# Weight and residual loads issued by GpSimd, masks on VectorE, and seven places for the first tiles of x

**Trace summary.** The page is one execution under the profiler, slowest core; times in us unless marked ns, Lnnn a source line. Parts: engine busy times, 40 slices in busy tenths (PEclk is TensorE's granted clock), DMA queues, the critical chain, the costliest instruction groups (busy, mean ns, idle before and its releaser), DMA issues.

```text
span 3977.0 us, 71844 instructions; the slowest of 8 cores (3916.4 to 3977.0 us)
## 1 busy us (share of the span) xinstructions
PE 3771.1 (95%) x19788; PEld 1786.8 (45%) x19788; DVE 2693.0 (68%) x3612; ACT 2285.3 (57%) x2254; POOL 728.9 (18%) x1316
## 2 busy tenths in 40 slices
PE   6999999999887889999999999999999999999998
PEld 3445444444443334444444444444444444444443
DVE  4676666646765556666766677777767788887781
ACT  5565555534543455555545666666646677777770
POOL 3445445401221110001111110001101011001110
PEclk9999999999999999999999999999999999999999
DMA  8445454365655974435555634445555644443546
GB/s 227 140 158 165 159 170 154 130 204 196 158 138 147 254 223 117 108 103 144 155 153 171 198 112 122 112 137 154 156 144 166 190 123 120 119 126 106 153 147 190
DMA packets 230014, 611.37 MB, mean 154 GB/s; under 512 B 35072, under 2 KB 35072, under 8 KB 216448
## 3 DMA queue, kind: packets, MB, share of 16 engines
q1 hardware_dynamic: 206784, 533.36, 47.0%
q0 software_dynamic: 22848, 73.42, 5.6%
HBM read 537.34 MB, written 73.53 MB: 154 GB/s over the span
## 4 chain that ended last, share of the span: by engine, by line
PE 70%; DMA 11%; DVE 6%; issue 5%; POOL 4%; ACT 2%; DVEq 0%; SPq 0%; POOLq 0%; ACTq 0%
PE P L1385 25%; PE P L1416 12%; PE P L1477 10%; PE P L1496 10%; PE P L1400 4%; PE P L1432 3%; PE P L1355 2%; DMA r_scr<-r 2%; DMA rb<-r_scr 2%; PE P L1346 2%; DVE st L1001 2%; POOL yb L913 2%; DMA cst<-r_scr 1%; DMA kt_scr<-kout 1%; DMA outT<-res 1%
## 5 line engine op out<-in xcount | busy, mean ns | idle before, releaser
L1385 PE MATMUL P<-xnT,wbf 128*128 128x512 bf16 x5632 | 1377.1, 381 | 40.3 <-DVE aa L1071 20.7
L1308 ACT ACTIVATE pb<-P,ccol 128x1024 bf16<-128x1024 f32 x832 | 908.5, 1112 | 363.4 <-PE P L1477 257.4
L1177 DVE TENSOR_TENSOR acc<-acc,pb 128x1024 f32<-128x1024 f32 x720 | 883.0, 1226 | 141.0 <-DVE acc L1177 61.3
L1385 PEld LDWEIGHTS P<-xnT,wbf 128*128 128x128 bf16 x5632 | 540.5, 98 | 638.5 <-issue 66.9
L1271 ACT ACTIVATE wbf<-raw,n 128x2048 bf16<-128x2048 uint8 (+1 forms) x304 | 538.7, 1774 | 296.7 <-PE P L1416 141.5
L1496 PE MATMUL P<-pb,kvb 128*128 128x512 bf16 (+14 forms) x2560 | 663.6, 341 | 45.7 <-DVE feat L1205 40.9
L1416 PE MATMUL P<-guT,wbf 128*128 128x512 bf16 x2816 | 693.8, 383 | 4.7 <-DVE guT L1081 3.6
L1477 PE MATMUL P<-qT,kvb 128*128 128x512 bf16 (+7 forms) x2560 | 668.6, 343 | 29.1 <-ACT pb L1308 20.8
L965 POOL TENSOR_TENSOR pb<-pb,mask_bf 128x128 bf16<-128x128 bf16 x512 | 289.2, 568 | 1624.3 <-ACT pb L1308 1075.6
L1311 ACT ACTIVATE pb<-P,ccol 128x896 bf16<-128x896 f32 (+6 forms) x448 | 303.4, 684 | 362.9 <-PE P L1477 282.3
L1180 DVE TENSOR_TENSOR acc<-acc,pb 128x896 f32<-128x896 f32 (+6 forms) x448 | 316.9, 707 | 207.3 <-POOL pb L965 173.7
(11 more groups left out here) (96 smaller groups left out, 2596.4 us busy)
## 6 DMA issues: line engine op xcount, KB each, us to landing
raw<-wgu SPq DMA_DIRECT2D x176, 512.0 KB, 4.5
kvb<-kt_scr SPq DMA_DIRECT2D x320, 256.0 KB, 3.6
kvb<-v_scr SPq DMA_DIRECT2D x320, 256.0 KB, 4.4
xb<-x_perm SPq DMA_DIRECT2D x64, 1024.0 KB, 6.2
raw<-wd SPq DMA_DIRECT2D x128, 352.0 KB, 4.3
wbf<-wq_scr SPq DMA_DIRECT2D x48, 512.0 KB, 5.7
wbf<-wo_scr SPq DMA_DIRECT2D x48, 512.0 KB, 5.4
raw<-wq_t SPq DMA_DIRECT2D x16, 1024.0 KB, 9.1
```

Source lines behind the costliest of these rows:

```text
L1177: e.tensor_tensor(out=acc[:], in0=acc[:], in1=pb[n % 4][:], op=ALU.add).then_inc(s_acc, 1)
L1308: e.activation(out=pb[n % 4][:], in_=SB[n % 2], func=AF.Exp, scale=EXPS, bias=ccol[q % 2][:, h:h + 1]).then_inc(s_e, 1)
L1385: gmm = e.matmul(out=BK[b], lhsT=wbf[it % 3][:, wo_ + dt * 128:wo_ + (dt + 1) * 128], rhs=xnT3[:, dt, :], start=(dt == 0), stop=(dt == 15))
```

**Starting point.**

| what | value |
|---|---|
| median of 3 runs | 4083.24 us |
| lowest and highest run | 3978.28 and 4393.58 us |
| profiled execution | 3979.02 us |
| its span, slowest core | 3977.0 us |
| spans of the 8 cores | 3916.4 to 3977.0 us |
| TensorE busy (matmul) | 3771.1 us, 95% |
| VectorE busy | 2693.0 us, 68% |
| ScalarE busy | 2285.3 us, 57% |
| GpSimd busy | 728.9 us, 18% |
| DMA moved | 611.37 MB, 154 GB/s |
| share of the hardware DMA queue, of the software DMA queue | 47.0%, 5.6% |

**Task.**

```python
# x: (2, 8192, 2048)
xn = layernorm(x)
q = rope(xn @ Wq + bq)          # 16 heads of 128
k = rope(xn @ Wk + bk)          # 4 key heads of 128
v = xn @ Wv + bv                # 4 value heads
attn = softmax(causal(q @ k.T / sqrt(128))) @ v @ Wo + bo
gate = silu(xn @ ((wq_gate - 128) * s_gate).T)      # 2048 -> 5632, 8 bit weights
up = xn @ ((wq_up - 128) * s_up).T
ffn = (gate * up) @ ((wq_down - 128) * s_down).T    # 5632 -> 2048
return x + attn + ffn
```

**Change tried.** Behind the key stage the weight items (`w`) and all residual loads (`res`) are issued by GpSimd and no longer by SyncE. The weight items that GpSimd issues have semaphores of their own. The 512 masks run on VectorE and no longer on GpSimd. The first seven tiles of x have seven places, three of them in memory that is used for something else later: two in `guT`, one in the value staging; two VectorE jobs wait until those places have been read. From the seventh tile on three places are used in turn. Ten gate and up pieces, not twelve, stand ahead of the first key product, and the planned times of the first jobs, the order of the first loads, and that of the key and value weight loads are changed.

```diff
@@ -23,7 +23,7 @@
 LN_EPS = 1e-5
 RSQRT_MAGIC = float(0x5F3759DF - 0x400000)
 
-NPRE = 12
+NPRE = 10
 NPOST = 16
 QR = 18
 QF = 20
...
@@ -67,12 +67,19 @@
 
 
 
-FIRST_STAT = [6.5, 12.7, 16.3, 20.0, 25.0, 33.5, 39.0, 47.0]
-FIRST_NORM = [13.5, 20.2, 24.4, 28.4, 32.4, 38.5, 45.0, 52.0]
+FIRST_STAT = [7.9, 13.3, 16.9, 21.0, 25.0, 31.0, 36.0, 40.5]
+FIRST_NORM = [13.5, 20.2, 22.9, 27.0, 33.0, 38.5, 44.0, 48.5]
 FIRST_T = [16.5, 22.5, 26.7, 30.7]
-FIRST_LOADS = [("x", 0), ("cst", 0), ("x", 1), ("x", 2), ("x", 3), ("w", 0), ("w", 1), ("x", 4),
-               ("w", 2), ("x", 5), ("x", 6), ("w", 3), ("x", 7), ("w", 4), ("tab", 0), ("w", 5)]
-T_AFTER = (0, 2, 4, 6)
+FIRST_LOADS = [("x", 0), ("cst", 0), ("x", 1), ("x", 2), ("x", 3), ("w", 0), ("x", 4), ("w", 1),
+               ("x", 5), ("w", 2), ("x", 6), ("x", 7), ("w", 3), ("tab", 0), ("w", 4), ("w", 5)]
+T_AFTER = (0, 1, 3, 5)
+
+X_SLOT = [0, 1, 2, 3, 4, 5, 6, 0, 0, 1, 2] + [(_n - 8) % 3 for _n in range(11, 68)]
+
+
+def x_before(tau):
+
+    return next((m for m in range(tau - 1, -1, -1) if X_SLOT[m] == X_SLOT[tau]), None)
 
 
 class Plan:
...
@@ -158,7 +165,8 @@
 
 def loads(n):
 
-    return sum(1 for m in range(n % 3, n + 1, 3) if plain(m) == plain(n))
+    return sum(1 for m in range(n % 3, n + 1, 3)
+               if plain(m) == plain(n) and (m < NEARLY) == (n < NEARLY))
 
 
 def copied(n):
...
@@ -269,15 +277,15 @@
             norm_key[tau] = FIRST_NORM[tau]
     for tau in range(68):
         nk = norm_key[tau]
-        before = norm_key.get(tau - (4 if tau < 7 else 3), -20.0)
-        sk = FIRST_STAT[tau] if tau < 8 else max(nk - 13.0, before + 8.0)
+        before = norm_key[x_before(tau)] if tau >= 7 else -20.0
+        sk = FIRST_STAT[tau] if tau < 8 else max(nk - 13.0, max(before, 52.0) + 8.0)
         p.on(p.dve, sk, "stat", tau)
         p.on(p.pool, sk + 3.8, "newt", tau)
         p.on(p.act, nk, "norm", tau)
         if tau >= 8:
-            p.on(p.sp, before + 0.2, "x", tau)
+            p.on(p.sp, max(before, 52.0) + 0.2, "x", tau)
     for i in range(8):
-        p.on(p.pool, (13.0, 20.0)[i] if i < 2 else 24.5 + 0.1 * i, "wkvl", i)
+        p.on(p.pool, 27.0 + 0.1 * i, "wkvl", i)
     for k, load in enumerate(FIRST_LOADS):
         p.on(p.sp, -10.0 + 0.01 * k, *load)
 
...
@@ -351,14 +359,14 @@
                 p.on(p.dve, p.t + 0.1, "rev", m, b)
                 p.on(p.sp if kind == "O" and q == 3 else p.pool, p.t + 1.0, "rst", m)
                 if m + 4 < len(RES):
-                    p.on(p.sp, p.t + 6.5, "res", m + 4)
+                    p.on(p.pool, p.t + 6.5, "res", m + 4)
             if kind == "U" and x == NHT - 1 and q < 3:
                 p.on(p.sp, p.t + 0.1, "xnT", q + 1)
             yield True
         yield False
 
     for m in range(4):
-        p.on(p.sp, kv_end + 8.0 + 0.1 * m, "res", m)
+        p.on(p.pool, kv_end + 8.0 + 0.1 * m, "res", m)
     p.on(p.sp, kv_end + 4.0, "qtab", 0)
     g = bg_pieces(late_jobs())
     while next(g):
...
@@ -438,7 +446,7 @@
             p.on(p.act, p.t + 0.05, "exp", n)
             U, i = PAIRS[n]
             if i >= 8 * q:
-                p.on(p.pool, p.t + 1.4, "mask", n)
+                p.on(p.dve, p.t + 1.42, "mask", n)
             if q == 0 or i:
                 p.on(p.dve, p.t + 1.45, "acc", n)
             if i == unit_pairs(U) - 1:
...
@@ -466,20 +474,20 @@
     cast = {}
     for n, it in enumerate(ITEMS):
         cast[n] = max(used[n - 3] + 0.15, cast[n - 1] + 0.01) if n >= 3 else (
-            28.0, 28.3, 35.5)[n]
+            28.6, 28.7, 35.0)[n]
         if not plain(n):
             p.on(p.dve, cast[n], "cA", n)
-            p.on(p.act, cast[n] + ((5.2, 6.2, 1.0)[n] if n < 3 else 0.0), "cB", n)
+            p.on(p.act, cast[n] + ((3.6, 7.3, 5.0)[n] if n < 3 else 0.0), "cB", n)
         if copied(n):
             p.on(p.pool, cast[n] + 2.0, "cp", n)
         if n < 6:
             continue
         if plain(n):
-            p.on(p.sp, cast[n], "w", n)
+            p.on(p.pool, cast[n], "w", n)
         elif NEARLY <= n < NEARLY + 3:
-            p.on(p.sp, max(cast[n - 3] + 2.2, T_end[67] + 1.0), "w", n)
+            p.on(p.pool, max(cast[n - 3] + 2.2, T_end[67] + 1.0), "w", n)
         else:
-            p.on(p.sp, cast[n - 3] + 2.2, "w", n)
+            p.on(p.sp if n < NEARLY else p.pool, cast[n - 3] + 2.2, "w", n)
     return p
 
 
...
@@ -582,14 +591,12 @@
     xc = put("xc", [128, 16 * 512], BF16, 16384)
     xc3 = xc.rearrange("p (a c) -> p a c", a=16)
     assert pos <= 229344, pos
-    xs = xb + [at("xs3", xc_off, [128, D], F32)]
-
-    def x_slot(tau):
-        return tau if tau < 4 else (tau - 4) % 3
+    xs = xb + [at("xs3", xc_off, [128, D], F32), at("xs4", gu_off + 20 * 1024, [128, D], F32),
+               at("xs5", gu_off + 28 * 1024, [128, D], F32), at("xs6", vst_off, [128, D], F32)]
 
     def x_loads(tau):
 
-        return 1 if tau < 4 else (tau - 4) // 3 + 2
+        return X_SLOT[:tau + 1].count(X_SLOT[tau])
 
     pos = phase
     raw = [put(f"raw{i}", [128, 8192], U8, 8192) for i in range(3)]
...
@@ -796,38 +804,22 @@
                         e.dma_start(out=xs[n][:], in_=x_q0[n * 128:(n + 1) * 128, :]
                                     ).then_inc(s_xl[n], 16)
                     else:
-                        e.wait_ge(s_nm, n - 3 if n < 7 else n - 2)
+                        if n >= 7:
+                            e.wait_ge(s_nm, x_before(n) + 1)
                         j = n - 4
-                        e.dma_start(out=xs[x_slot(n)][:], in_=x_in[j * 128:(j + 1) * 128, :]
-                                    ).then_inc(s_xl[x_slot(n)], 16)
+                        e.dma_start(out=xs[X_SLOT[n]][:], in_=x_in[j * 128:(j + 1) * 128, :]
+                                    ).then_inc(s_xl[X_SLOT[n]], 16)
                 elif kind == "tab":
                     if n:
                         e.wait_ge(s_krt, 4 * n)
                     e.dma_start(out=tab[:], in_=ktab_in[:, n]).then_inc(s_tab, 16)
                 elif kind == "w":
                     wk, q, x, half = ITEMS[n]
-                    if plain(n):
-                        wait_item_free(e, n)
-                        wait_copy(e, ITEM_AT[(wk, 0, x, 0)])
-                        src = (wq_scr if wk == "Q" else wo_scr)[:, x]
-                        e.dma_start(out=wbf[n % 3][:, 0:2048], in_=src).then_inc(s_pl[n % 3], 16)
-                        continue
                     if n >= 3:
                         e.wait_ge(s_cA, NCAST[n - 2])
                         e.wait_ge(s_cB, NCAST[n - 2])
-                    if NEARLY <= n < NEARLY + 3:
-                        e.wait_ge(s_nm, 68)
-                        e.wait_ge(s_T, 136)
-                    if wk == "G":
-                        src, dst = wgu_in[:, x], (raw0 if n < NEARLY else raw)[n % 3][:, 0:4096]
-                    elif wk == "D":
-                        src = wd_in[:, x, half * 2816:(half + 1) * 2816]
-                        dst = raw[n % 3][:, 0:2816]
-                    elif wk == "Q":
-                        src, dst = wq_in[:, x], rawf[n % 3][:]
-                    else:
-                        src, dst = wo_in[:, x], rawf[n % 3][:]
-                    e.dma_start(out=dst, in_=src).then_inc(s_wl[n % 3], 16)
+                    e.dma_start(out=raw0[n % 3][:, 0:4096], in_=wgu_in[:, x]
+                                ).then_inc(s_wl[n % 3], 16)
                 elif kind == "rs":
                     e.wait_ge(s_rec, n + 1)
                     e.dma_start(out=r_scr[n].rearrange("(p t) -> p t", t=4),
...
@@ -952,18 +926,53 @@
                     e.wait_ge(s_own, n - 3)
                     e.dma_start(out=xo_scr[q - 1][:, :, j * 128:(j + 1) * 128],
                                 in_=own3[:, :, :]).then_inc(s_ost, 16)
+                elif kind == "w":
+                    wk, q, x, half = ITEMS[n]
+                    if plain(n):
+                        wait_item_free(e, n)
+                        wait_copy(e, ITEM_AT[(wk, 0, x, 0)])
+                        src = (wq_scr if wk == "Q" else wo_scr)[:, x]
+                        e.dma_start(out=wbf[n % 3][:, 0:2048], in_=src).then_inc(s_pl[n % 3], 16)
+                        continue
+                    e.wait_ge(s_cA, NCAST[n - 2])
+                    e.wait_ge(s_cB, NCAST[n - 2])
+                    if NEARLY <= n < NEARLY + 3:
+                        e.wait_ge(s_nm, 68)
+                        e.wait_ge(s_T, 136)
+                    if wk == "G":
+                        src, dst = wgu_in[:, x], raw[n % 3][:, 0:4096]
+                    elif wk == "D":
+                        src = wd_in[:, x, half * 2816:(half + 1) * 2816]
+                        dst = raw[n % 3][:, 0:2816]
+                    elif wk == "Q":
+                        src, dst = wq_in[:, x], rawf[n % 3][:]
+                    else:
+                        src, dst = wo_in[:, x], rawf[n % 3][:]
+                    e.dma_start(out=dst, in_=src).then_inc(s_wg[n % 3], 16)
```

(53 more changed lines are left out.)

**Outcome.** The edit cost 2.0% of the run time.

The changed kernel is slower: 1.020 times the time of the kernel before, 95% interval 1.012 to 1.0279. The lowest execution of each is 4043.0 against 3944.6 us, and the profiled execution of the changed kernel took 4075.0 us, that of the kernel before 3979.0 us.

The account below looks back on a forecast made before the run. The prediction took the kernel to be bound by its matmuls, TensorE busy 95% of the span, with only some of 206 us idle time to win. Sum: 3979 - 6 - 15 - 3 + 5 = 3960 us, range 3930 to 4060.

Parts of the forecast that it names:

- three gains and a small loss: Whole kernel: 6 us won at the start, 15 and 3 us in the attention, 5 us lost at the end.
- 15 us won on head outputs: Attention: TensorE's 40.9 us wait for head output shrinks by 15 us once blocking loads leave SyncE's queue for GpSimd.
- the sentence on the other side: GpSimd's in-order jobs and masks behind VectorE's blocked jobs could give 4080 us; slower by over 2% had chance 0.05.
- Its first half: GpSimd runs its jobs in order, so a weight load stands behind a result store; no separate size given.
- The second half: Masks wait behind VectorE's blocked jobs, costing up to 0.2 us on each of the 512 masks.
- Masks: VectorE: 250 ns a mask, 128 us in all, against 173.7 us of waits gone; about 45 us won, off the path.
- TensorE's 4.6 us: TensorE's 4.6 us of waits on GpSimd's masks go, and about as much comes back as waits on VectorE.
- Start: Before the attention: tiles 4 to 6 load without waiting, key stage begins two pieces of work earlier; 6 us won.
- The 3 us on weight casts: Attention: TensorE's 18.7 us wait on a weight cast may give 3 us.
- End: Last 16 projections: their loads land later if GpSimd issues them more slowly; 5 us lost.

**Why the prediction was wrong.**

**The cause.** Forecast were 3960 us and a range of 3930 to 4060, from 3979 us before, by three gains and a small loss. Moving the weight and residual loads from SyncE to GpSimd is what costs. The changed kernel takes 1.020 of the time before (1.012 to 1.0279); with the loads alone given back to SyncE it took 1.0023 (0.9947 to 1.0098), while the masks moved alone took 0.9934 (0.9864 to 1.0003). By the mean core, three kernels with these loads on GpSimd take 29 to 33 us more than the kernel before, and two with them on SyncE 0.5 and 11 us more. Much of the loss needs one thing more, the DMA round trip by which each head's 1/sum goes to DRAM and comes back: with that trip cut out of both kernels they took 3890.9 and 3879.3 us, 0.3% apart. Not all of it does. The changed kernel begins its attention over 9 us earlier with the trip or without it; counted from there it loses about 43 us of the mean core with the trip (33, and the 9.8 won at the start) and about 20 us without it.

**The step that failed: 15 us won on head outputs.** The prediction said that the round trip stands in SyncE's queue behind loads that block, and would be issued sooner once they were gone. The timeline of the kernel before says that it hardly ever stood there. From the end of the reciprocal on VectorE to the issue of the store on SyncE took 0.1 us at the median of the 64 heads, and 0.15 to 0.37 us at the mean, on each of the eight cores. With the loads on GpSimd that mean is 0.08 to 0.10 us, so about 9 us of trip time were won on a core in all 64 heads together, and only a part of a trip's time ever reaches TensorE. The trip is long because its two transfers take long to land. From the reciprocal to the head output it took 9.9 us at the mean on core 2 before the change and 11.4 us after it. DMA issues of that core behind the key stage, before and after (count, size, median us from issue to landing):

```profile
cst<-r_scr SPq DMA_DIRECT2D x32, 256.0 KB, 5.8
rb<-r_scr SPq DMA_DIRECT2D x32, 256.0 KB, 5.5
...
r_scr<-r SPq DMA_DIRECT2D x64, 2.0 KB, 2.4
```

```profile
cst<-r_scr SPq DMA_DIRECT2D x32, 256.0 KB, 6.8
rb<-r_scr SPq DMA_DIRECT2D x32, 256.0 KB, 6.6
...
r_scr<-r SPq DMA_DIRECT2D x64, 2.0 KB, 3.5
```

So there was next to no queue to be freed from. TensorE's own wait for head outputs did fall by about what was forecast (40.9 to 18.8 us), but not by the forecast's means. With only the loads moved it did not fall (36.1 us at the mean of the eight cores, before 33.2); with only the masks moved to VectorE it did (16.3 us). The agreement is luck, and shows how little one line of waits says: VectorE's wait for the trip rose from 148.5 to 230.2 us on the slowest core, and TensorE's waits now stood under masks (51.1 us) and exponentials (54.3 us, before 20.8). In one place of the changed kernel, at 1427 us, the 2 KB store was issued at once behind its reciprocal and took 14.8 us to land; the head output that waited for it held VectorE for 14.0 us, and TensorE stood for 7.9 us of these at a mask of 0.2 us behind it. The longer landing is not shown to come from the moved loads. Where only the loads were moved the read back landed in 4.9 and 5.2 us on core 0 and in 6.5 and 6.7 us on core 7. Where only the masks were moved, a kernel that lost nothing, it landed in 6.4 and 6.6 us on core 2, and the whole trip took 11.0 us there. It varies with the pair of cores and the execution, whoever issues the loads. The Trainium skill, DMA: Bandwidth & Descriptors, section SWDGE vs HWDGE vs iDMA, has each DMA engine take turns between the rings that GpSimd and SyncE feed; by that rule the short trip would share the engines with GpSimd's 310 MB where it had followed them in one ring. No run here shows it: landings nearly as late as those of core 2 came with all these loads on SyncE too.

**The cost that the sum left out.** Beside 5 us at the end the sum put nothing down for GpSimd's fixed order; that cost stood only in the sentence on the other side. It had a weight load stand behind a result store in GpSimd's order, and masks behind blocked jobs of VectorE, for up to 4080 us; the profiled execution took 4075.0. A loss of over 2% got a chance of 0.05. Its first half is borne out in kind. With the loads alone moved, GpSimd stood 350.9 us in all (244.8 and 106.1, core 6) in front of residual loads whose buffer was still being stored, with masks and weight loads behind them, and TensorE's waits for residual rows rose from 1.4 to 21.2 us and those for masks from 4.7 to 24.1 us (the waits of each core added up, and the mean of the eight cores taken). Those waits were on SyncE before, 188.1 and 131.4 us on its slowest core, and did little harm there: moved, not removed. The Trainium skill, Perfetto Trace Analysis, section Tensor Engine Instruction (MATMUL, LD_WEIGHTS), calls ScalarE, VectorE and GpSimd strict FIFO; the trace agrees, with a 0.44 us mask that came 10.42 us late behind such a load. In the changed kernel GpSimd stood 413.4 us (285.6 and 127.8) in front of such loads, but no mask is behind them any more and TensorE's waits for residual rows are only 4.0 us. What is late there is a weight: VectorE and ScalarE together waited 31.7 us for loads of the output weights (mean of the eight cores), where it had been 5.8 us. How much of the lost time comes by this way is not known; without the round trip GpSimd's waits and the late weights are nearly as long (34.4 us for the weights) and the kernel loses less than half as much behind its start. The second half, masks behind VectorE's blocked jobs, is seen in the changed kernel's trace, but masks moved alone cost nothing (0.9934 of the time before).

**Masks: the size was right, the account of waits was not.** A mask takes 220 ns on VectorE, 250 had been estimated (from additions of 707 ns, whose mean is 512 columns and not the 576 that was said), and VectorE's busy time rose by 70.8 us (2693.0 to 2763.8). Forecast was that TensorE's 4.6 us come back as about as much. It was 51.1 us. With the masks alone moved it was 50.7 us at the mean of the eight cores, and the kernel was no slower: the wait for head outputs had halved, and executions of one kernel differ by 53 us (3977.7 to 4030.3 us for the kernel before in that set), so waits read in one execution can't place a loss of 30 us.

**Start: right in sign, and low.** 6 us were forecast. The attention begins 9.8 us earlier (959.1 to 949.3 us, mean of eight cores), and 9.2 us earlier in the two kernels without the round trip (961.6 to 952.4). The 3 us on weight casts were low too: 18.7 to 3.6 us.

**End: right in sign.** 5 us of waits for the last projections' weights were forecast, 2.5 us came (4.6 to 7.1 us, mean of eight cores).

**A term that was missing: the clock.** 41.5 us of the 96.4 are matmuls that ran slower. Stretches of core 2 from 960 to 1300 us, before and after (span of the stretch, busy time and count of TensorE first, then of its weight loads, VectorE, ScalarE and GpSimd; at the end the granted clock, the DMA share and GB/s):

```profile
960.00:1300.00 340.00, 276.02 (x1546) 135.61 (x1575) 211.46 (x331) 149.20 (x185) 78.94 (x140) 0.92 0.58 146
```

```profile
960.00:1300.00 340.00, 292.58 (x1560) 139.07 (x1558) 221.83 (x451) 146.24 (x183) 38.95 (x72) 0.86 0.59 144
```

1560 matmuls took 292.58 us at a mean clock of 0.86, where 1546 had taken 276.02 us at 0.92; TensorE had stood idle for 47 us of the stretch after the change and for 64 us before it. Nearer still, from 1020 to 1040 us of the changed kernel TensorE was busy for 13.73 of 20 us at a granted clock of 1.00, and from 1040 to 1060 us the clock was 0.83. A share of 1 is the upper level of 2.4 GHz, so part of the stretch ran at 1.2 GHz. With the round trip cut out the slowest core's clock was 0.994 and its matmuls took 3752.7 us. Over whole executions the clock goes with the waits: in the changed kernel core 2, with 252 us of waits of TensorE, had a mean clock of 0.979, and core 7, with 146 us, 0.994. In the stretch above it doesn't: the lower clock came with less idle time. That the waits bring the clock down was not tried by itself.

**How large the loss is.** The 2.0% is measured on one chip with few executions, and the kernel before was quick there (3944.6 and 3978.3 us). On the two other chips its undisturbed executions had means of 4010.7 us (seven) and 4026.5 us (five). The changed kernel's two at 4059.0 us mean are 1.2% and 0.8% above these, though on another chip. By the mean core it is 30 to 33 us, 0.8%. That there is a loss and that it comes with the moved loads is borne out in all three sets of runs; its size is nearer to 1% than to 2%.

**What to carry to other kernels.**

Before you credit a transfer with leaving a crowded queue, measure the time from the event that makes it ready to its issue; if that is a tenth of a microsecond, the queue isn't what it waits for, and the time is in the landing. A blocking wait moved from one engine to another takes everything behind it along: ask what stands behind it in the new list, and never put a wait on a store's landing in front of short work that TensorE needs. A wait that falls by the forecast amount doesn't prove the forecast either: move each part alone and see which of them makes it fall. Where each of many heads makes a trip through DRAM in front of an in-order engine, look at that trip first: cutting it out of the kernel before, normalization and all, took 3.4% off the time here, and most of the spread between cores.

**What the runs showed of the hardware.**

The cores go in pairs, 0 and 1, 2 and 3, 4 and 5, 6 and 7. In the profiled execution of the changed kernel cores 2 and 3 took 4073.4 and 4069.7 us and cores 4 and 5 4039.4 and 4033.8 us, where cores 6 and 7 took 3946.5 and 3909.4 us, with 224 to 230 us of waits of VectorE for the round trip on the pair 2 and 3 and 80 to 88 us on the pair 6 and 7. In other executions other pairs were the long ones. The Trainium skill, HBM Reference, section Specifications (TRN2), has two cores share one memory domain and its bandwidth; these pairs agree with it, though no run here turned one core of a pair off. None of this was visible with the trip cut out, when all eight cores stood within 25 us, so the spread reaches the time mainly through those transfers: the rest of the traffic went on as before, at 153 GB/s over the span against 150 in the changed kernel.

A DMA issue costs GpSimd about as much as a small operation on data: 543 ns at the mean for a weight load of 512 KB, where one of its masks took 568 ns and the same mask on VectorE 220 ns.
